# Final stage of a fused two-layer cross-attention kernel: the eight expert outputs shared out over VectorE, ScalarE and GpSimd

### What does this kernel compute?

```python
out = out @ w_out                                      # 512 -> 256
x = x + jnp.tanh(g_xattn[1]) * layer_norm(out, out_gamma)
xn = _layernorm(x)
probs = jax.nn.softmax(xn @ Wg + bg, axis=-1)          # 256 gate columns
idx = jnp.argmax(probs, axis=-1)
p = jnp.take_along_axis(probs, idx[..., None], axis=-1)[..., 0]
e_idx = idx % 8                                        # eight experts
h = jax.nn.relu(jnp.einsum('bsd,edf->besf', xn, We) + be[None, :, None, :])
onehot = jax.nn.one_hot(e_idx, 8)
x = x + jnp.tanh(g_ffn[1]) * jnp.einsum('besf,bse->bsf', h, onehot) * p[..., None]
```

### What does the change do?

VectorE folds experts 0 to 3 (`accumulate`). ScalarE multiplies experts 4 to 7 by their one-hot columns into `part` (`parts`), GpSimd adds the four up and adds the bias row (`total_of`), and VectorE adds this sum to its own (`merge`) one tile later. Rectifying and weighing is one ScalarE operation per tile (`rectify`), and the last addition one VectorE operation per batch (`finish`), with `tanh(g_ffn[1])` in it. The gate bias enters by two matmuls of one row per tile into the same PSUM row, and the maximum, its index and the exponential read the logits from PSUM; the maximum is taken ahead of the exponential. The norm with `out_gamma` is one pass for mean and gamma and one for deviation, tanh and residual. Negating the maximum and scaling the deviation have two tensors as operands (`zeros`, a broadcast `tanh_g`). Each of the four weight pieces has a buffer of its own; `ot` is loaded first, added by VectorE and GpSimd half each, and rounded in four parts; the last weight piece's low part is made after the second norm of batch 0; a square root is taken right after the tanh. Of the diff, allocations, semaphores, unchanged lines and the removed lines, which stand above, are left out.

```diff
+            def add(b):
+                pool.wait_ge(o_loaded[b % 2], 32 * (b // 2 + 1))
+                pool.tensor_tensor(ot[b % 2][:], ot[b % 2][:], ot2[b % 2][:], ALU.add).then_inc(o_whole, 1)
+            def low(b):
+                pool.wait_ge(o_hi_ready, OC + b)
+                pool.tensor_tensor(ot_lo[:], ot[b % 2][:], ot_hi[:].bitcast(F32), ALU.subtract).then_inc(o_ready, 1)
+            def total_of(b, s):
+                n = QT * b + s
+                mine = part[s % 2]
+                pool.wait_ge(part_ready, EH * n + EH)
+                pool.tensor_tensor(mine[:, 0:2, :], mine[:, 0:2, :], mine[:, 2:4, :], ALU.add).then_inc(sum_made, 1)
+                pool.wait_ge(sum_made, 2 * n + 1)
+                pool.tensor_tensor(mine[:, 0, :], mine[:, 0, :], mine[:, 1, :], ALU.add).then_inc(sum_made, 1)
+                pool.wait_ge(sum_made, 2 * n + 2)
+                pool.wait_ge(be_moved, 2 * b + s // 2 + 1)
+                pool.tensor_tensor(mine[:, 0, :], mine[:, 0, :], be_rows[:, s, :], ALU.add).then_inc(summed, 1)
             pool.memset(eps[:], EPS).then_inc(made, 1)
+            pool.wait_ge(o_loaded[0], 32)
+            for c in range(OF, OC):
+                pool.tensor_tensor(ot[0][:, c, :], ot[0][:, c, :], ot2[0][:, c, :], ALU.add).then_inc(o_whole, 1)
...
+            pool.memset(ones[:].bitcast(F32), 1.0).then_inc(made, 1)
+            pool.memset(zeros[:], 0.0).then_inc(made, 1)
+            pool.wait_ge(loaded, 16 * 5)
+            pool.tensor_copy(bg_hi[:], bg_raw[:]).then_inc(bg_ready, 1)
+            pool.wait_ge(bg_ready, 1)
+            pool.tensor_tensor(bg_lo[:], bg_raw[:], bg_hi[:].bitcast(F32), ALU.subtract).then_inc(bg_ready, 1)
+            add(1)
...
+                if b + 1 < B:
+                    low(b + 1)
+                total_of(b, 0)
+                if b + 2 < B:
+                    add(b + 2)
+                for s in range(1, QT):
+                    total_of(b, s)
...
+            load_o(0)
+            load_w(0)
+            load_w(1)
...
+            load_w(2)
+            load_w(3)
+            sync.dma_start(xin[:, 0], x2s[0].rearrange("(s p) d -> p s d", p=P)).then_inc(x_loaded[0], 16)
...
+                    for c in range(OC):
+                        if b == 0 and s == 0:
+                            pe.wait_ge(o_ready, c + 1)
+                        ins = product3(pe, tp[s // 2][:, (s % 2) * D:(s % 2 + 1) * D],
+                                       [((ot_hi[:, c, s * P:(s + 1) * P], ot_lo[:, c, s * P:(s + 1) * P]), out_weights(c))],
+                                       start=c == 0, stop=c == OC - 1)
...
+                    pe.wait_ge(w_ready, 2)
+                    pe.wait_ge(bg_ready, 2)
...
+                    row = lg[s // 2][:, s % 2, :]
+                    product3(pe, row, [(stat(b, s)[c], (w_hi[:, WG + c * D:WG + (c + 1) * D],
+                                                        w_lo[:, WG + c * D:WG + (c + 1) * D])) for c in range(KC)],
+                             stop=False)
+                    pe.matmul(row, ones[:], bg_hi[:], start=False, stop=False)
+                    ins = pe.matmul(row, ones[:], bg_lo[:], start=False, stop=True)
...
+                n = QT * b + s
                 for i in range(4):
+                    if n and i < 2:
+                        pe.wait_ge(ex_read, EH * (n - 1) + 2 * (i + 1))
+                    elif n:
+                        pe.wait_ge(part_ready, EH * (n - 1) + 2 * (i - 1))
...
+            pe.wait_ge(w_ready, len(pieces))
...
+                pe.wait_ge(exped, QT * (b + 1))
...
+            def weights(i):
+                at, n = pieces[i][0:2]
+                act.wait_ge(w_loaded[i], 16)
+                act.activation(w_hi[:, at:at + n], w_raw[i][:], ACT.Copy).then_inc(w_hi_ready, 1)
...
+            def parts(b, s):
+                n = QT * b + s
+                if n >= 2:
+                    act.wait_ge(merged, n - 1)
+                for e in range(EH):
+                    act.wait_ge(ex_full, 4 * n + 2 + e // 2 + 1)
+                    act.activation(part[s % 2][:, e, :], ex[2 + e // 2][:, e % 2, :], ACT.Copy,
+                                   scale=hot[:, s, EH + e:EH + e + 1]).then_inc(part_ready, 1)
+            def rectify(b, s):
+                act.wait_ge(merged, QT * b + s + 1)
+                act.wait_ge(weight_ready, b + 1)
+                if b:
+                    act.wait_ge(res_ready, b)
+                act.activation(rect[:, s, :], acc[:, s, :], ACT.Relu, scale=weight[:, s:s + 1]).then_inc(rect_ready, 1)
+            for c in range(OC):
+                if c < OF:
+                    act.wait_ge(o_first, c + 1)
+                else:
+                    act.wait_ge(o_whole, c - OF + 1)
+                act.activation(ot_hi[:, c, :], ot[0][:, c, :], ACT.Copy).then_inc(o_hi_ready, 1)
+                if c == 0:
+                    weights(0)
...
+            for i in range(1, len(pieces)):
+                weights(i)
+            act.wait_ge(loaded, 80)
+            act.activation(tanh_g[:], g_raw[:], ACT.Tanh).then_inc(tanh_ready, 1)
+            act.wait_ge(made, 1)
+            act.activation(root[:], eps[:], ACT.Sqrt)
+            norms[0].scalar(act, 0, eps[:])
+            norms[1].scalar(act, 0, eps[:])
+            turned_high(0)
...
+                    act.activation(probs[:, s, :], lg[s // 2][:, s % 2, :], ACT.Exp, bias=neg_max[:, s:s + 1],
                                    accum_out=total[:, s:s + 1]).then_inc(exped, 1)
+                if b:
+                    rectify(b - 1, QT - 1)
+                act.wait_ge(hot_ready, b + 1)
+                parts(b, 0)
...
+                if b:
+                    act.wait_ge(summed, QT * b)
...
+                if more:
+                    norms[0].scalar(act, b + 1, eps[:])
+                parts(b, 1)
+                rectify(b, 0)
+                if more:
+                    norms[1].scalar(act, b + 1, eps[:])
+                parts(b, 2)
+                rectify(b, 1)
+                if more:
+                    turned_high(b + 1)
+                parts(b, 3)
+                rectify(b, 2)
+            rectify(B - 1, QT - 1)
...
+                src = [tp[s // 2][:, (s % 2) * D:(s % 2 + 1) * D] for s in tiles]
+                norm = norms[0]
...
+                norm.stats_of(dve, steps, src)
+                dve.wait_ge(norm.sums_ready, b + 1)
+                for s in tiles:
+                    ins = dve.scalar_tensor_tensor(att[:, s, :], src[s], norm.mv[:, s, 0:1], gamma_row[:],
+                                                   ALU.subtract, ALU.mult)
+                dve.wait_ge(norm.roots_ready, b + 1)
+                steps.link(dve.reciprocal(norm.rstd[:], norm.dev[:]))
+                steps.link(dve.tensor_tensor(scale[:], norm.rstd[:], tanh_g[:, 0:1].broadcast_to([P, QT]), ALU.mult))
                 dve.wait_ge(x_loaded[b], 16)
+                for s in tiles:
+                    ins = dve.scalar_tensor_tensor(xin[:, b, s, :], att[:, s, :], scale[:, s:s + 1], xin[:, b, s, :],
+                                                   ALU.mult, ALU.add)
...
+            def choose(b):
+                dve.wait_ge(gated, b + 1)
+                if b:
+                    dve.wait_ge(exped, QT * b)
+                for s in tiles:
+                    ins = dve.max(top[:, s, :], lg[s // 2][:, s % 2, :])
+                steps.link(ins)
+                dve.tensor_tensor(neg_max[:], zeros[:], top[:, :, 0], ALU.subtract)
+                for s in tiles:
+                    ins = dve.max_index(top_i[:, s, :], top[:, s, :], lg[s // 2][:, s % 2, :])
+                ins.then_inc(max_ready, 1)
+                dve.wait_ge(max_ready, b + 1)
+                steps.link(dve.tensor_scalar(e_i[:], top_i[:, :, 0], E - 1, None, ALU.bitwise_and))
+                steps.link(dve.tensor_copy(e_f[:], e_i[:]))
+                if b:
+                    dve.wait_ge(hot_turned, b)
+                    dve.wait_ge(part_ready, EH * QT * b)
+                dve.tensor_tensor(hot[:], iota_e[:].unsqueeze(1).broadcast_to([P, QT, E]),
+                                  e_f[:].unsqueeze(2).broadcast_to([P, QT, E]), ALU.is_equal).then_inc(hot_ready, 1)
...
+            def invert(b):
+                dve.wait_ge(exped, QT * b + QT)
+                if b:
+                    dve.wait_ge(rect_ready, QT * b)
+                dve.reciprocal(weight[:], total[:]).then_inc(weight_ready, 1)
...
+            def accumulate(b, s):
+                n = QT * b + s
+                if b:
+                    dve.wait_ge(rect_ready, n - QT + 1)
+                for e in range(EH):
+                    dve.wait_ge(ex_full, 4 * n + e // 2 + 1)
+                    if e:
+                        dve.wait_ge(ex_read, EH * n + e)
+                        ins = dve.scalar_tensor_tensor(acc[:, s, :], ex[e // 2][:, e % 2, :], hot[:, s, e:e + 1],
```

(170 more changed lines are left out.)

31 lines of the change are left out of this document (8 added, 23 removed).

### What did one profiled run look like?

How to read it: one execution, slowest core, us unless ns; L and a number is a source line. 1 busy time by engine, 2 the same in 40 slices (tenths; PEclk the granted TensorE clock), 3 DMA queues, 4 the chain that set the end, 5 groups by cost and what they waited for, 6 DMA issues and landing times. The chain is left out here.

```text
span 2484.6 us, 46624 instructions
## 1 busy us (share of the span) xinstructions
PE 2172.1 (87%) x13540; PEld 1873.8 (75%) x13540; DVE 1856.9 (75%) x3416; ACT 1536.8 (62%) x2731; POOL 416.7 (17%) x465
## 2 busy tenths in 40 slices
PE   7599899899996767999999999978879989992787
PEld 6488687687785657999999999966667777772665
DVE  5799899899996566667767767734377778873887
ACT  3399799798894326666666666633368778872121
POOL 1230030300001002100010110023023333333200
PEclk9799999999998878999999999988889999995888
DMA  7621222212114746657656666636555544525100
GB/s 248 227 73 39 68 72 56 65 40 63 43 39 127 254 162 223 243 204 248 244 200 241 234 214 231 240 103 213 204 136 130 123 121 119 132 64 190 51 9 17
DMA packets 228494, 354.70 MB, mean 143 GB/s; under 512 B 79110, under 2 KB 137242, under 8 KB 228300
## 3 DMA queue, kind: packets, MB, share of 16 engines
q1 hardware_dynamic: 211388, 311.10, 39.3%
q0 software_dynamic: 9232, 28.83, 3.5%
q10 hardware_dynamic: 7680, 12.59, 2.1%
HBM read 271.47 MB, written 76.62 MB: 140 GB/s over the span
## 5 line engine op out<-in xcount | busy, mean ns | idle before, releaser
L1002 DVE TENSOR_TENSOR a_pt_lo<-a_t,a_pt_hi 128x512 fp32r<-128x512 f32 x768 | 501.8, 685 | 102.2 <-ACT a_pt_hi L896 82.8
L896 ACT ACTIVATE a_pt_hi<-a_t 128x512 fp32r<-128x512 f32 x768 | 432.1, 598 | 134.7 <-PE a_t L816 81.2
L816 PE MATMUL a_t<-a_ident,a_p 128*128 128x128 f32 x3072 | 433.1, 280 | 31.7 <-DVE a_pt_lo L1002 30.5
L889 ACT ACTIVATE a_p<-a_s,a_nmax 128x1024 f32<-128x1024 f32 x384 | 428.6, 1116 | 44.0 <-DVE a_nmax L994 34.0
L816 PEld LDWEIGHTS a_t<-a_ident,a_p 128*128 128x128 f32 x3072 | 359.8, 142 | 119.7 <-DVE a_pt_lo L1002 47.8
L1938 DVE TENSOR_TENSOR e_w_lo<-e_raw,e_w_hi 128x1024 fp32r<-128x1024 f32 x276 | 325.0, 1227 | 36.4 <-ACT e_w_hi L1833 36.1
L829 PE MATMUL a_o<-a_pt_hi,a_vz 128*128 128x512 f32 x768 | 340.6, 444 | 10.4 <-issue 8.2
L994 DVE CUSTOM_DVE_ANT_0 a_s<-a_s,a_bias 128x1024 f32<-128x1024 f32 x256 | 312.9, 1223 | 5.1 <-PE a_s L805 3.6
L805 PE MATMUL a_s<-a_ks,a_qs 128*128 128x512 f32 x768 | 271.1, 408 | 43.8 <-DMA a_ks<-k0s 20.6
L830 PE MATMUL a_o<-a_pt_lo,a_vz 128*128 128x512 f32 x768 | 305.2, 397 | 0.0
L1833 ACT ACTIVATE e_w_hi<-e_raw 128x1024 fp32r<-128x1024 f32 x276 | 276.4, 1085 | 27.7 <-DMA e_raw<-in_L_ffn_W_dram 14.4
(11 more groups left out here) (380 smaller groups left out, 4197.7 us busy)
## 6 DMA issues: line engine op xcount, KB each, us to landing
e_raw<-in_L_ffn_W_dram SPq DMA_DIRECT2D x276, 512.0 KB, 5.6
a_ks<-k1s SPq DMA_DIRECT2D x64, 256.0 KB
a_ks<-k0s SPq DMA_DIRECT2D x192, 64.0 KB
k1s<-r_k_hi SPq DMA_DIRECT2D x8, 1024.0 KB, 4.3
k1s<-r_k_lo SPq DMA_DIRECT2D x8, 1024.0 KB, 7.3
v1s<-g_v_st SPq DMA_DIRECT2D x8, 1024.0 KB, 5.1
a_qs<-q1s SPq DMA_DIRECT2D x64, 128.0 KB
a_kl<-k1s SPq DMA_DIRECT2D x32, 256.0 KB
```

Source lines behind the costliest of these rows:

```text
L816: ins = pe.transpose(t_ps[t % 2][:, u * P:(u + 1) * P], p[j % NP][:, u, t * P:(t + 1) * P], ident[:])
L889: act.activation(p[j % NP][:, t, :], s_ps[t % 2][:], ACT.Exp, bias=nmax[:, jb, t:t + 1], scale=-1.0, accum_out=sums[:, jb, t:t + 1]).then_ ...
L896: act.activation(pt_hi[t % NB4][:], t_ps[t % 2][:], ACT.Copy).then_inc(hi_moved.sem, 1)
L1002: dve.tensor_tensor(pt_lo[t % NB4][:], t_ps[t % 2][:], pt_hi[t % NB4][:].bitcast(F32), ALU.subtract).then_inc(lo_moved.sem, 1)
```

### How fast was the old version?

| | |
|---|---|
| median of 3 runs | 2481.31 us (2477.48 to 2483.58) |
| the profiled execution | 2486.6 us, span of its core 2484.6 us |
| mean granted TensorE clock | 0.931 of full speed |
| the last stage | from about 2247 us to the end |
| TensorE busy, whole span | 2172.1 us (87%) |
| VectorE busy, whole span | 1856.9 us (75%) |
| ScalarE busy, whole span | 1536.8 us (62%) |
| GpSimd busy, whole span | 416.7 us (17%) |

### What happened to the run time?

Faster: a run takes 1.1% less time than it did.

| | before | changed |
|---|---|---|
| median, first comparison | 2480.58 us (2477.48 to 2483.58) | 2452.43 us (2449.81 to 2455.11) |
| ratio | | 0.9885 (95% interval 0.987 to 0.99) |
| profiled execution: its time, span | 2486.6, 2484.6 | 2449.81, 2448.1 |
| last stage begins (first write of `f_eps`) | 2247.2 | 2232.6 |
| last stage, to the end of the span | 237.4 | 215.5 |

The kernel became 28.2 us faster; 2450 was predicted, within 2436 to 2466. But the two profiles differ by more in their spans, 36.5 us, and only 21.9 of it lie in the last stage. The other 14.6 us lie in the six stages that are the same in both. So the last stage is read by itself here, in three stretches that the trace marks: to the first gate results; from there to the gate results of batch 3; and the rest.

The account below looks back on a forecast made before the run. VectorE bounds the last stage's loop, then TensorE at 41 us per batch. Three batches save 23 us, the opening 7, the last batch nothing: 30 us, from 2481 to about 2450, range 2436 to 2466.

Parts of the forecast that it names:

- The forecast for the three batches: First to last gate results in the last stage: 126 us instead of 149, 23 saved, with one more us of waits per batch.
- the step that TensorE would become the bound: Loop over the batches: TensorE work of 41 us per batch, against about 30 on VectorE, 18 on ScalarE, 19 on GpSimd.
- VectorE time taken away: Loop: 16 expert operations, 9.4 us per batch, leave VectorE and smaller passes go or shrink, leaving about 30 us per batch.
- The opening, 7 us forecast: Opening of the last stage: savings of 2.2, about 2.3, 1.5 and 2 us, against 1 us lost, together 7.
- Two of the seven: Counted in the opening: the maximum no longer waits for GpSimd, 2 us saved.
- The other five: Opening: shared halves' sum 2.2, last weights' low part moved about 2.3, stretched VectorE pass gone 1.5, against final weight work 1.
- a VectorE pass stretched by GpSimd: Opening of the last stage: this pass goes, 1.5 us saved.
- GpSimd's traffic: Last stage: GpSimd busy three times as long stretches VectorE operations (0.35 us took 4.47); sets the range's upper part.
- the gates at 5.5 us: Loop over the batches: gates take about 5.5 us of TensorE's 41 us per batch.
- The last batch, no gain forecast: Last batch: saves nothing; TensorE work plus a longer tail through GpSimd's sums, merge and ScalarE about equals VectorE's present need.
- The slower case: Loop: hand-over gaps keep TensorE's clock low, expert tiles near twice 5.76 us, fifteen more us per batch; slower 0.03.
- Its 2515: Whole kernel: the time in us near which the slower case would end.

### Why was the prediction right in its total, and where its terms missed?

**The time and the main cause.** The forecast was 2450 us, 30 less, all in the last stage; measured was 2452.43, 28.2 less, and 21.5 less in a second comparison on another occasion. The main cause of the gain is that VectorE stopped bounding the loop over the batches. In the three batches between the first and the last gate results VectorE was 86% busy. It is 65% busy now, and TensorE, at 93%, sets the time: 149.1 us went to 127.4 and, in a second profile, 123.1. In the chain of waits over these batches (each step followed back to the work that released it) VectorE had some 96 us and TensorE 38; now it is 13 and 106. The forecast for the three batches was 126. This term held in its size, and with it the step that TensorE would become the bound.

**What did it.** The forecast counted the share of the experts together with the smaller VectorE passes, as VectorE time taken away, and did not say what either is worth in time. VectorE's busy time adds up about as counted: the share alone, put into the kernel before, took it from 127.9 to 103.1 us in the three batches, all of the change except the share to 103.7, and both to 83.2. The time doesn't add up. The three batches took 126.8 us with the share alone, 129.7 with all but the share, 127.4 and 123.1 with both; what the second part took off VectorE became mostly idle time of VectorE. In whole stages: 237.4 before, 219.0 with the share alone, 213.9 with all but the share, 215.5 and 210.4 with both. Since the last two span 5 us for the same kernel, whether the share is worth anything on top of the rest isn't settled; by these profiles it is at most 3.5 us, a loop shorter by 2.3 to 6.6 us against a last batch longer by 3.0.

**Not the same bound.** That the share alone does as well in the loop as both together is in part a coincidence. With it alone VectorE still had the larger part of the chain, some 60 us against TensorE's 46. Its TensorE also had less to do, since the two one-row matmuls per tile that now add the gate bias belong to the rest of the change. With the whole change but without these bias matmuls the three batches took 118.2 us, 8.6 less than with the share alone, which hasn't got them either. So by these single profiles the rest of the change takes some 8 us more off the loop and gives most of it back through those matmuls.

**The opening, 7 us forecast.** Two of the seven, the maximum that no longer waits for GpSimd, lie behind the first gate results: there the negation took 0.17 us instead of 2.73, as forecast, inside the loop's time. The other five did not come: up to the gate results it took 49.4 and 49.7 us before, 49.8 and 49.0 after. The step that failed is this term. The norm's statistics did begin earlier, 23.1 us after the stage's start instead of 28.4, 5.3 us gained. Two costs took it back. First, the gates: 9.27 us instead of 4.98. The gate bias, taken from VectorE, became eight one-row matmuls on TensorE, at the lower of its clock levels here (granted 0.50); the forecast had no term for them. With these matmuls left out the gates took 4.82 us, at 0.60 on average. Second, GpSimd: the forecast counted a VectorE pass stretched by GpSimd as gone. It came back in the pass that writes the residual: 5.94 us, where it takes 1.68 when GpSimd's sum of batch 1 is begun later; with that one wait added, the opening was 44.5 us. The Trainium skill, SBUF — State Buffer, section "Who interferes with whom", says that a VectorE instruction with two SBUF inputs contends with a GpSimd instruction that reads SBUF, and calls this an exclusive lock. The trace agrees: the pass with two SBUF inputs took 5.94 us beside a GpSimd sum of 4.49 us that began with it, 4.3 more than alone, while three folds that read one operand from PSUM took their usual 1.66 us with a GpSimd addition of 1.28 us begun 0.11 us before them.

**GpSimd's traffic.** The forecast named this as the cost, since GpSimd would be busy three times as long. In the three batches it nearly was, 52.5 us instead of 19.1. But the time by which VectorE's operations there ran longer than the shortest of their kind was 12.2 us in all, against 14.0 before and 12.8 with the share alone. So the cost did not grow, and fewer such collisions are not where the gain came from either.

**The gates in the loop.** The same bias matmuls cost 2.3 us per batch there: 5.1 against 2.84 us without them. Without them the three batches took 118.2 us. The forecast had no such term. It took the gates at 5.5 us, from a stretch of the kernel before that took 5.49 at a granted clock of 0.50; at 1.00 the same 24 matmuls take 2.84. The two errors nearly cancelled, which is luck, and one reason why 126 was met.

**The last batch, no gain forecast, 0.7 us measured.** Right, and for the reason given: the tail through GpSimd's three additions, the merge and ScalarE takes what VectorE gives. Without the share this stretch was 35.3 us instead of 38.3.

**The total was met by more than its reasons.** In the stage 21.9 us were gained in the first pair of profiles (237.4 to 215.5) and 26.7 in the second (237.1 to 210.4), not 30. The medians differ by 28.2 and 21.5, and the start of the last stage alone, behind six unchanged stages, lay between 2232.6 and 2248.9 us in profiles of the same kernel. That the first comparison came within 3 us of the forecast is therefore partly luck.

**The slower case** that the forecast named was TensorE at its lower clock with expert tiles near twice 5.76 us. (Its 2515 doesn't follow from its own numbers: fifteen us more in each of three batches, on 2481, less the 7 of the opening, is 2519.) It showed for a moment only: 8.05 and 8.08 us for two tiles of batch 0. The granted clock was 0.70 in the second, behind a stretch in which TensorE was busy 8.2 of 13.6 us; in the other profile of the same kernel TensorE was busy 10.4 of 12.7 us ahead of that tile, the clock was 1.00 and the tile took 5.86 us. Over the three batches the clock rose from 0.87 to 0.93.

### What carries over to other kernels?

When two parts of a change each relieve the same engine, don't add up their gains; try each alone. Here each alone gave most of what both gave together, and what the second took off VectorE became mostly idle time. Then look at what bounds each variant, for two variants with the same time need not have the same bound. Work moved onto the engine that will be the next bound is not free, however small: a bias of one row cost 2.3 us per batch there, and more where the clock was low. Where GpSimd reads SBUF for several us, look for the VectorE pass with two SBUF inputs that starts beside it, and move the one that has slack.

### What did the runs show of the hardware?

- A pair of one-row matmuls between full ones of the same 256 columns costs more than two full ones: starts 0.20 to 0.23 us apart around and inside the pair, 0.11 to 0.12 between full ones. Eight of them, two per tile, made the gates of a batch 5.1 us instead of 2.84 at a granted clock of 1.00, and 9.27 (granted 0.50) instead of 4.82 (granted 0.60).
- Making small factors from two tensors doesn't free VectorE from GpSimd. The scale of 4 columns took 3.12 us and the negated maximum 1.83 beside GpSimd, 0.16 to 0.17 away from it. The stretched scale ended with GpSimd's sum, at 2305.3 us. From the changed kernel, the last line being one away from GpSimd:

```profile
2300.66 4.61 POOL L2463 TENSOR_TENSOR f_ot<-f_ot,f_ot 128x2048 f32<-128x2048 f32 x1
2302.16 3.12 DVE L2732 TENSOR_TENSOR f_scale<-f_norm_rstd,f_tanh_g 128x4 f32<-128x4 f32 x1
...
2388.22 0.17 DVE L2732 TENSOR_TENSOR f_scale<-f_norm_rstd,f_tanh_g 128x4 f32<-128x4 f32 x1
```

- With all experts on VectorE, GpSimd's work fell beside the choice of the expert and stretched one-tensor operations of four columns as well, to 3.15 and 4.51 us instead of 0.17. Each ended when a GpSimd operation did:

```profile
2340.09 3.15 DVE L2751 TENSOR_SCALAR f_e_i<-f_top_i 128x4 uint32<-128x4 uint32 x1
2343.27 4.51 DVE L2752 CAST f_e_f<-f_e_i 128x4 f32<-128x4 uint32 x1
```

```profile
2338.62 4.59 POOL L2467 TENSOR_TENSOR f_ot_lo<-f_ot,f_ot_hi 128x2048 fp32r<-128x2048 f32 x1 [43.82 <-ACT f_ot_hi L2672]
2343.17 4.58 POOL L2463 TENSOR_TENSOR f_ot<-f_ot,f_ot 128x2048 f32<-128x2048 f32 x1
```
